# A second set of attention buffers for batches 1 and 3, their projections in other PSUM banks, value products as a chain of their own, and a new fixed order

### What does this kernel compute?

```python
x = x + L0_attn(ln(x))     # gated linear attention: 16 heads of 8x8 state, a scan over the 1024 tokens
x = x + L0_ffn(ln(x))      # 8 experts, best 2, hidden 352
x = x + L1_attn(ln(x))     # conv of 3 taps, silu, selective scan with 16 states, gate, output product
x = x + L1_ffn(ln(x))      # 8 experts, best 2, hidden 128, and a shared expert of 256

# attention, per token
lam = clip(sigmoid(decay) * (1 + 0.2 * sigmoid(tanh(x@cs1 + b1) @ cs2 + b2)), 0, 0.9995)
state = state * lam + k * v          # per head, 8x8
y = sum_over_e(q * state);  out = y @ Wo
```

### What does the change do?

Batches 1 and 3 get their norm, k, q, decay and hidden buffers in `arena_c` (batches 0, 2 and 4 to 7 stay in `arena_a`; the hidden buffer of batches 0 to 3 moves too), and the turns and projections of batches 1 to 3 go to banks 4 and 5. Their norm waits for the last output sum of the batch two before; the first state-space norm waits for the last sum of batch 3. Value products leave chain A for a chain `t`. The taps move within `arena_c`. Three waits are added on VectorE between batches for the rings of `kv`, `S` and `qs`. `ORDER` is replaced as a whole: it keeps its 4944 letters; the last output sum of the first eight batches stands at letter 166 to 2777 before and nearly the same after, and the first state-space step moves from letter 205 to 650.

```diff
-            return steps + [("a_value", b, k) for k in range(VK)]
+            return steps
+            "t": [("a_value", b, k) for b in range(B) for k in range(VK)],
...
+        early = 64 + 2 * E * P
+        proj_a.append([arena_c[:, early + i * T:early + (i + 1) * T] for i in range(4)])
+        late = (RDA + RR) * T + 2 * E * R["B"]
+        hid_a.append(arena_c[0:DH, late:late + T])
...
+        EARLY = 4
+        normA, kT, qT, lam = ([proj_a[int(b < EARLY and b % 2 == 1)][i] for b in range(B)] for i in range(4))
+        hid = [hid_a[int(b < EARLY)] for b in range(B)]
...
+        SPARE_BANKS = {s: [(C_BANKS if s == "C" or 0 < b < EARLY else A_BANKS) for b in range(B)] for s in "AC"}
...
-                return [(f"A{b}.{n}{h}", A_BANKS[h], "a_act")]
+                return [(f"A{b}.{n}{h}", SPARE_BANKS["A"][b][h], "a_act")]
...
-                if b:
-                    U.wait_filled(wt, f"{s}{b - 1}.o{NH - 1}")
+                before_it = b - 2 if s == "A" and 0 < b < EARLY else b - 1
+                if before_it >= 0:
+                    U.wait_filled(wt, f"{s}{before_it}.o{NH - 1}")
+                if s == "C" and b == 0:
+                    U.wait_filled(wt, f"A{EARLY - 1}.o{NH - 1}")
...
+                elif b:
+                    wt.wait_ge(a_scanned.sem, a_scanned.at(b - 1, last_in(k, 2) + 1))
```

More of the change, by code:

```diff
@@ L74 @@
 ORDER = (
[L75 to L119, removed]
@@ L120 @@
-    "GQIFJZIFOGFOGQJFQOIGOFGIJOGFFQQIFOGJOGFIOIGIFQOOFOIJGIJFJOFIGIQJOIQIQOJQJQJQQJQJQGQQ"
+    "AAAAAAAAAAAAAAAAAAAAWAWAAAAAPWWWtAoWstoqksototssqoqwksoqqttwktsokwqtkwswtwoqstowqsoqswotkkwsttoqwttkwwwtqosw"
+    "soqwAswoWsqqwAoAAAsqqAWAwWAWAAAAAPAAAAAPAAAAAttAAotkPsoqPoPwkPsqsottqwsPoPsotkwqttkqoPwPksoswPttswqqosotqsko"
+    "wqwsotkqwqotswsoqPwqWsPtwqtPoAAwotswsqwAWqPkPwwAAAPWAAwAAPAPAWPAAXAAAXAAAtXoAPAXoAXAAXtkkssoXqoPtqWkstwPottK"
+    "swwktXwqoqtRkskPwttoRtkPwsqXwoPsKqostoqsPwqoqXPsPotwsXwRPqwqtoseokqMwLTtsMosRqKoTULUMqLtVwUTwVNsAUeRqsUPSKqe"
@@ new lines @@
+    "ZTMwRURALwwUAAKALZVNUTULwMeVKUVVTLVUAUPSAMAAPNKUPLPATVZLAAZUeXNPUAAUMPXSeRAAAXLVAAAAALVAPAPVUNAUVoXLSRKtZUUs"
+    "toLVsqTURNMVotUsUTkUXtPLVLKMqkoPwswKVkeKLTqXXUPtMqoPsUtRwkUostqweoRLwkZVStLsUtPNUkXVosoLqwqkXsXtKPUMPtoTVZqo"
+    "swCLqVtUPwNqostwsTUowkesqqVLPXMZRVUwotPsAqoqUSswLLoeeZPtwPSMNPqRPKSAtwUwULTwsqVwUVAUwAANSPKAUALRPTPZKAVNULMP"
+    "PUZeVSRLAPTGGUVPMPPAGPNAGLeSAGSUPZPLPPAeNATPGPURAVMZUKPAALNAAPAeAKUVLUAASRTVZPUAeKMAtVLXeRoVTNUUUVtZLVMRoLsN"
+    "UKsqoSVRZtUqsNkosUkGqVRtLwTZtXMGwTUotSULUqteXkwLsoTVtoVUKUwtXLsTowkewqVMqsUskNMoqtCskULVqMwoKVUokqetUsXLwtCX"
@@ new lines @@
+    "kLRLVCCUCCKZCCXCtCoLsCSUXCCUqXCoCsKXstXCoqCXKwSCostCCwSXCCNCCLqCCCsCAZVCeCwotTCqNSwMAbVZwwXsLUqUCdqwXAANVqRw"
+    "wdcbTAXAxhwUxAeAApPXMAAxdAAAcXAPAUbALZbAhAAAAUAApcbLUeVddctNyZhxLAtPyPTKpddhMbcRSVeRUZNTobKkxLyVocctpkMhLxRU"
+    "pssyPoXhseqtoUNVUPxPtbZVTLRPeUKMyRPobsxVphSkqLUSwdtPVxNPcdPZTUbLyUMKkUhVwePodSRbKpqPSZLeGNpwPdUcysqkLVLMhoUs"
+    "tZVNkMqTxURVtoesKxhTVTVLqUULLbwNGUSMwktpcUUUoRstTyoMqsKwstUySVqoVSRcdZpTKkbtheUsqwLoyVpxtURewNNcqwtdLoVecUwL"
+    "shoKUsRbqVZxwqUTVdNthSNZowMwKsLsLtMZLUeGqURoSGUbyUVKdxBpwqySLTUbUVSqcUAMRSVLRTZsVpewNyqALhUxdSwwAGcKUpZyNLAZ"
@@ new lines @@
+    "wAPPKhLAAVAAMPAeAPpULyTUUVAPxhUVRMeAcUGPTLVUPLApTGPNyCAMVPMVPCKCGPUCCSUCALPPeLPUPCKNLVZUUPCCeRCACTCVZAPCPCML"
+    "CCXCULCACAPSAVAACCCKCtPKRPTCCCCXAAoXCSCCsCNCbMPXXktPobsZCoqUVeCNtVLcXLRVUUZUsXqXewPxoXxULqXoXhdXZXxXbsPVRStK"
+    "SUkNtqoPVNtMdeLXebTcplhdvuubxcXkXsKwblvccZUNRTpwPZhtspUyxwXnhybboddqLkMUqVTxdVKLnUtUsKLyhVeULNVeacUtxRokwppo"
+    "hSsMdZSqVqoRkdtcbsUVpkoXUswLKxhLsPpTeNdTMtRcMLoSckbUZLhVyteMVUUTwPxywZPwpqxyVhNUKLUUNPoqtLyUbVZPpxRhRKdVdwdL"
+    "SPNRZsSSyUGUtsGqcoGTPMUPtpUbqTVdseKeLLNMVchopxbZUSytLTUVwcxRbNhBUUKwysVoVhLvTLpuMqwRqlcvxesAGuyhKlUbepdyRqTZ"
@@ new lines @@
+    "UNGcAUwVnMwbnVdaqyeRUwKSLUNZUpdcLxhyLcwLGpUVMxSyVLZUSZKhVNpTRUeyCUACCLMKSGLVRCUeCwAAZVUNMTCGALUVKUALTCGNAACC"
+    "VMUCZeULLPVCZVNAPCUCULTCUTUAUVSPTMRRPLMGVCUKKCMSPLVVCRPCUCACTLPCPMSUCUPPKeGPCPCPVPKLUKUeLCPCPNCCCPCCPCVGCPVN"
+    "ZUZSLNTVeULXRbZcXLAbRdCUSNAUxSAMeKcVebxUdRXdAAULXXhSAXXAchATpPbMpXAAxctZSAAVNotKTPLUZhUXAVsVLUUdoxMLbyyUeNhL"
+    "bVZRexdXyKtdepPsRqkVpuoblcLZcthxlUNoutbbvVxyPhlSdNsPcddXueZopqdwyuqPXnnlTKvXcpxvUkkhMsPhyaxbpPnbkyPPkthSvXse"
+    "LqdcxUowSKLKPUSMbpncXwahTVXPUeXPSPXwstqRNXtcUpVRGxodUbwhVLocbksdyTRLKPykwNZqRSpcMxBVZetMsKpxLhRGTVedMLUbcTUU"
@@ new lines @@
+    "TqLpGdtKKoRNyhTdSsqbGMoRyNeSUtZVwyVxpcZNKsTTxhUeoKNtMRypqVcKxheewMqyRZGVpRSUTUoLyKkGKNhVwyLpSRMesVwtSCMeSCLq"
+    "sGRoTZqCNsSKRLtCKGZeLoCeGwUCZwDtsTMNUMwUZVNZtqoCLswTMqwwCULqTeGCCCwoCCGGVCeRVsCCKqNMwPLSCCVPTGSZCCMKPCKPCCPC"
+    "UCPCLUSCPePGCCLVCPGPCPVPSGCNGPPZCNRPPCZZbdRNeGPTcSNMTUxGcPGNMbKZRVRTdLKPhbMxUTMLXehVxbTddhXLeeZRpLMUVSZKpcSR"
+    "NPVcUKXVSbMNeULZpXTyxLhPpZyTXUNbxXMXNVdxXdZPcLShXUbPpePucPVXKdhpbXXcXSydxXehbXpxbcXNXXdyybKyXPxPPxydhZNpGybc"
+    "bxPSvducSlPSyclhxulcnpbZnydShpvuvhBpdRyTbRRxcTahcnvbdpUhUxpylhMxdRcGVcLMGdTnUUaKyLMULMypKVZeNheUxPRSpRhLyLTp"
@@ new lines @@
+    "VyCKVLGCCUCNCCVSVCCeVTZUMLRUUNCUCUCTSCLUeUVCKVLZGCCCCVUMRPNCCLCCZUCCNCLCCCZVCCCKeUTUCUNUMRVCTePKbLCMZUGCcVUL"
+    "bGcxVKPSNULULdRxdMTbbVULLeUKhVGGpTSUPLdcVyxhUdeRbKNMRZTZNdMLbeSVxpLPZSPhUPUyLPVcKbSyxURcULPpUMhxVGdepbcddKGV"
+    "VhpRTTNxSyeZhehUcbLcpUNbUyUxZTyVUKGhVLNBUdcMpUxcGPPRpVRUdybdUKSLGMyGVTPyueSbhLxKNypLGVNVhpxZhxvLdhcdZcTbplub"
+    "bMlMPPUvxVpUcPyRUhKRnyxPZenLxcPRdddpLPbUyLMcTVLUhVVUMcaepTTLUUNLUhyVulyKVZSupxhlvNGpMRSyCPUCvCCCCZLNLZVUUnCM"
+    "nTVCeeUSaPKUNCLCCVCSSCUCGZPCCLPXKCCUVCCCCXCCPCCCNCLCeCCKVKXCCUPbCbcULdXxdXcXhXdybXXVxXcSXdbXpSddxhyehXXpdbpX"
@@ new lines @@
+    "cPxPhPXbcZxpdybPhXxcyhyeSpcupXNdbcKPZbKPSxhubplvxcXhbPpcPvxKPhybulexhGPvRdGyppRlcPdlxeRyucnRydeTbexdRbMhGTUv"
+    "MyhLnLUTpMTLycaMpddVxUnKcVKhabpxneRbZThyMLKRVZcVSNpLUPNUVNZxPhMZyTpKNBRcxZLGRMGGSeKyNdTULVhZVpUyNTUeNyCMTCSL"
+    "CCNeVRUZCMLTGMNZMKRSeCTVKSSUGCSZPRCPVPUCCGRGKLMTRCKeVCLKSGUCRPTGZMLSNCTCeKMPCeCRPCPTNeUSPKZMVCPGGNPUCCPPLGLP"
+    "PPCRCZBeVGUSCSCCLCCNPTZCVVCCTMNUMRCPCLPKbXXPZecVRludZdeCblNMvxcKuKbcLbhpevTKdeNRcbXcxUdLTMVZeSUnlXXhSpblxhSu"
+    "XKKpXXdnuXVyybSXXxZNXedbaNdvTdLyXhxhUXxceynUXcyveXydhpbZpxhxpXMcKnXbyacKxSpdhpVLdNcbhpVXcxbhSxdhpdZRebcyyNxR"
@@ new lines @@
+    "ZTRUGTTGbUpMdhxyphdScNRVKSbcMpKRMVxehcbSULLTKVZVRLMLMNZUypcGxTZhyNyypURdMLTxyKZhZVRGULeNGKNMMpSCyRCeTZCVeLLC"
+    "SMUNTSCRMRSeUTCVCZVCTeKCSNUTCKCUNCSCCZCCPNLMCVLRZTNTRUVMCCKMZCCCPLCKRCGCPVUULeCMSZCTeNCTRPKCCSULCePVMCbNcCRV"
+    "CbKPLUVbGVuPxLPZGlSxvdNhhSdeuRcbpPKGPePTNxZPPRGphPMyNGTGdKSPPUxlyGPGZdcKPdXbKyTGdhbMUpRLdSPevZBTGVnGeeMcxLRc"
+    "SbehKKnaXpVcMbTUVXMLGpZyXxNXcbhuZxNuvellhpNvXUXxSdcKSZbXLpLVyXXnxhZacpbynySVXSSUcxSNGGNdhZbKdydGbyRTxyRphpdR"
+    "hUccMexybhTppxxdeVdURGeKcLTcUhNbdGGGbhTRppKceMVMxRdyLNyyUcTMeSNZTLVyZMLhxSNGpRKKVKeRZMUMTUySRheLNpRKVZCeZCCL"
@@ L121 @@
+    "CMVNCELVZUTUSMVTeELRZNTEUMNeEUESEEuVLVSTvLuEKlvZlNUNGMEGSZEVaGenZnuLTvvNGSuEUSGnFVEnlJaFMNFJlJQOFZGOGFJOJQFO"
+    "FOJFQOJLGSRIQFKeOJFIQOFJOOFOFOFSSQZQJQIIOJFQIJIQIJQQOFJGQOJQJIQQIOIIIGGGQGGGGGGIIIIG"
 )
@@ L237, in build @@
         arena_a = sb("arena_a", [P, 8 * T])
-        normA = arena_a[:, 0:T]
-        kT, qT, lam = (arena_a[:, i * T:(i + 1) * T] for i in (1, 2, 3))
+        proj_a = [[arena_a[:, i * T:(i + 1) * T] for i in range(4)]]
         kv = arena_a[:, 4 * T:5 * T].rearrange("p (r n) -> p r n", n=HW)
-        hid = arena_a[0:DH, 4 * T:5 * T]
+        hid_a = [arena_a[0:DH, 4 * T:5 * T]]
         at = 5 * T
@@ L281, in build @@
         normC, xs = hb[:, 0, :], hb[:, 3, :]
-        taps = hb[:, 1, 0:3 * D].rearrange("p (i d) -> p i d", d=D)
+        early = 64 + 2 * E * P
+        proj_a.append([arena_c[:, early + i * T:early + (i + 1) * T] for i in range(4)])
+        late = (RDA + RR) * T + 2 * E * R["B"]
+        hid_a.append(arena_c[0:DH, late:late + T])
+        assert early + 4 * T <= (RDA + RR) * T and late + T + 3 * D <= (RDA + RR + 2 * RB + 3) * T
+        taps = arena_c[:, late + T:late + T + 3 * D].rearrange("p (i d) -> p i d", d=D)
+        EARLY = 4
+        normA, kT, qT, lam = ([proj_a[int(b < EARLY and b % 2 == 1)][i] for b in range(B)] for i in range(4))
+        hid = [hid_a[int(b < EARLY)] for b in range(B)]
         sp_abs, sp_log, bc_f = dA[:, 0, :], dA[:, 1, :], dA[0:BC, 2, :]
-        NORMED = {"A": normA, "C": normC}
+        NORMED = {"A": normA, "C": [normC] * B}
+        SPARE_BANKS = {s: [(C_BANKS if s == "C" or 0 < b < EARLY else A_BANKS) for b in range(B)] for s in "AC"}
         xnT = sb("xnT", [P, T])
@@ L509, in added_up, with last_in @@
             return f"A{b}.o{h}" if f == EF - 1 else f"A{b}.m{k}"
+        def last_in(k, ring):
+            return max(j for j in range(VK) if j % ring == k % ring)
         ups_so_far = [0]
@@ L520, in fills @@
                 s, b, h = args
-                return [(f"{s}{b}.ln{h}", A_BANKS[h] if s == "A" else C_BANKS[h], "a_act" if s == "A" else "c_act")]
+                return [(f"{s}{b}.ln{h}", SPARE_BANKS[s][b][h], "a_act" if s == "A" else "c_act")]
             if name == "a_in":
                 b, n, h = args
```

(42 more changed lines are left out.)

### What does the profiler show before the change?

The page is one execution under the profiler, slowest core; times in us unless marked ns, Lnnn a source line. Parts: engine busy times, 40 slices in busy tenths (PEclk is TensorE's granted clock), DMA queues, the critical chain, the costliest instruction groups (busy, mean ns, idle before and its releaser), DMA issues.

```text
span 1691.5 us, 28754 instructions
## 1 busy us (share of the span) xinstructions
PE 1368.8 (81%) x9192; PEld 921.5 (54%) x9192; DVE 1357.3 (80%) x2194; ACT 945.0 (56%) x1667; POOL 922.5 (55%) x544
## 2 busy tenths in 40 slices
PE   6777999998899859988796578789577766857688
PEld 2453778765676546765564436556335532544365
DVE  6897887889997969859994987689699588667946
ACT  2313455467657736676546665675655763576551
POOL 1104041872732873638788768610588567754676
PEclk9997999999999989998998689899889987978899
DMA  8903365858984858878887878998588779887953
GB/s 273 255 17 100 107 184 165 208 172 284 276 248 140 265 180 282 244 209 267 238 220 172 244 238 227 296 294 286 167 267 233 166 212 280 215 222 213 290 124 69
DMA packets 293903, 361.56 MB, mean 214 GB/s; under 512 B 33753, under 2 KB 234361, under 8 KB 293497
## 3 DMA queue, kind: packets, MB, share of 16 engines
q1 hardware_dynamic: 251512, 328.12, 63.4%
q0 software_dynamic: 42240, 31.61, 10.4%
HBM read 306.09 MB, written 55.50 MB: 214 GB/s over the span
## 4 chain that ended last, share of the span: by engine, by line
issue 13%; PE 12%; DVE 7%; DMA 6%; POOL 6%; ACT 5%; SPq 2%; POOLq 0%; DVEq 0%; ACTq 0%
POOL x L883 4%; DMA arena_c<-bc_rows 2%; DMA xg<-rows 2%; PE bank L988 2%; POOL rows L864 2%; PE bank L1095 1%; DMA x<-outs,slot_idx 1%; PE bank L1115 1%; DVE arena_c L1505 1%; DVE arena_c L1519 1%; PE bank L1060 1%; DVE arena_c L1514 1%; DMA rows<-xrow,slot_idx 1%; PE bank L1035 1%; PE bank L1104 1%
## 5 line engine op out<-in xcount | busy, mean ns | idle before, releaser
L883 POOL DMA_INDIRECT x<-outs,slot_idx x240 | 478.8, 1995 | 178.7 <-issue 86.9
L864 POOL DMA_INDIRECT rows<-xrow,slot_idx x240 | 358.9, 1495 | 243.8 <-ACT xrow L1224 92.4
L988 PE MATMUL bank<-arena_c,ident 128*128 128x512 f32 x512 | 274.3, 666 | 70.9 <-DVE arena_c L1505 70.8
L1519 DVE TENSOR_TENSOR_SCAN arena_c<-arena_c 128x1024 f32<-128x1024 f32 x128 | 295.4, 2309 | 0.9
L906 PE MATMUL bank<-xT_ring,mix 128*128 128x128 f16 (+1 forms) x1296 | 244.6, 226 | 51.6 <-DVE mix L1689 16.1
L908 PE MATMUL bank<-xT_ring,mix 128*128 128x128 f16 (+1 forms) x1296 | 244.1, 226 | 0.0
L907 PE MATMUL bank<-xT_ring,mix 128*128 128x128 f16 (+1 forms) x1296 | 244.0, 226 | 0.0
L1060 PE MATMUL bank<-mix 128*128 128x128 f32 (+1 forms) x1296 | 182.3, 285 | 34.6 <-ACT yrow L1322 24.6
L1060 PEld LDWEIGHTS bank<-mix 128*128 128x128 f32 (+1 forms) x1296 | 166.1, 197 | 69.9 <-issue 64.4
L906 PEld LDWEIGHTS bank<-xT_ring,mix 128*128 128x128 f16 (+1 forms) x1296 | 140.5, 108 | 95.8 <-issue 66.6
L988 PEld LDWEIGHTS bank<-arena_c,ident 128*128 128x128 f32 x512 | 98.6, 211 | 169.4 <-DVE arena_c L1505 87.5
(11 more groups left out here) (225 smaller groups left out, 2330.9 us busy)
## 6 DMA issues: line engine op xcount, KB each, us to landing
arena_c<-bc_rows SPq DMA_DIRECT2D x256, 512.0 KB, 5.8
mix<-weights_B SPq DMA_DIRECT2D x168, 352.0 KB
mix<-weights_B SPq DMA_DIRECT2D x168, 192.0 KB
xg<-rows SPq DMA_DIRECT2D x156, 129.0 KB, 4.1
outs<-yrow SPq DMA_DIRECT2D x156, 128.0 KB
mix<-weights_D SPq DMA_DIRECT2D x144, 128.0 KB
mix<-weights_D SPq DMA_DIRECT2D x144, 64.0 KB
rows<-mix SPq DMA_DIRECT2D x3, 2580.0 KB, 14.1
```

Of the source, the lines that this page charges most:

```text
L864: pool.indirect_dma_start(out=xs_d[q % ROW_SETS], out_offset=bass.IndirectOffsetOnAxis(ap=slot_idx[:, q % RJ, c, j:j + 1], axis=0), in_=xr ...
L883: pool.indirect_dma_start(out=x[:, b, j, :], out_offset=None, in_=y_d[q], in_offset=bass.IndirectOffsetOnAxis(ap=slot_idx[:, q % RJ, c, i ...
L988: last = pe.matmul(bank[C_BANKS[h]][:], ident[:], half(hb[:, n % RR, :], h), start=(n == 0), stop=(n == NS - 1))
L1519: dve.tensor_tensor_scan(hb[:, n % RR, :], dA[:, n % RDA, :], hb[:, n % RR, :], 0.0, ALU.mult, ALU.add).then_inc(c_scan.sem, 1)
```

### What were the times without the change?

| what | before |
|---|---|
| median of 3 runs | 1686.48 us (1677.24 to 1687.58) |
| the profiled execution, its span | 1693.6 us, 1691.5 us |
| mean granted TensorE clock | 0.921 |
| TensorE matmul busy | 1368.8 us (81%) |
| VectorE busy | 1357.3 us (80%) |
| ScalarE busy | 945.0 us (56%) |
| GpSimd busy | 922.5 us (55%) |
| value products, 256 matmuls (L939) | 147.8 us, idle before them 32.0 us, mostly until VectorE's product with k (L1457) |
| chain that ended last | issue 13%, TensorE 12%, VectorE 7%, DMA 6%, GpSimd 6%, ScalarE 5% |

### Did it help?

The kernel now needs 0.93% more time.

The changed kernel takes 1704.73 us (median of 13 runs, 1694.18 to 1709.31) against 1688.09 us before (13 runs beside it): ratio 1.0093, 95% interval [1.0074, 1.0111]. It is slower by 0.9%, about 16.6 us. The forecast was 1673 us, 1650 to 1697.

The account below looks back on a forecast made before the run. From 80 to 160 us neither TensorE nor VectorE was full; they wait for each other. Removing 13 us of VectorE's waits, with the reordered tail as zero, give or take 15 us, gave 1686 - 13, about 1673 us, range 1650 to 1697.

Parts of the forecast that it names:

- The change frees the early attention: Early attention: batches 1 to 3 start without the handover, removing about 13 of VectorE's 19.3 us of waits.
- the bank stays single: Attention value products: TensorE waits 24.7 us for VectorE to empty their one shared bank; this ping-pong remains inside a batch.
- The later part is only reordered, which counts as zero: The tail, with experts and gathers: only reordered, counted as zero with some 15 us uncertainty either way.
- The strongest way to the other side: After 500 us: one badly placed expert block delays GpSimd's scatters and gathers; early gain lost and 15 us more, about 1702 us.
- within 1%: Whole kernel: time within 1% of before, chance 0.46, against 0.42 for faster and 0.12 for slower by over 1%.
- The state space's start now depends on batch 3: State space's start: its new dependence on batch 3 was named within the slower case of about 1702 us.

### Why was the prediction wrong?

**The main cause.** The kernel became 16.6 us slower because its order behind the first 300 us was replaced. With the new buffers and banks, the new order up to 300 us and that of before behind it, the kernel took 1684.7 us; with the new order throughout, 1704.7 us. Of these 20 us (17 by the ratios to the kernel before, 0.9990 and 1.0093), 11.5 to 13.8 belong to the order between 300 and 430 us, where putting back that of before brought 1691.0 us. Putting it back only from 300 to 375 us, the entry into the state space, already brought 1694.0 us.

**"The change frees the early attention": right, but sized three times too large.** The prediction took 13 us from VectorE's 15.0 us of waits for value products and 4.3 us for the decay. Those were totals up to 500 us; up to 300 us, which is as far as the four batches concerned reach, they were 8.9 and 3.9. They became 7.7 and 0.9, 4.2 us less, and the last output sum of batch 3 came 4.1 us earlier. Most of the decay's wait went and most of the value products' stayed; this fits second buffers beside a single PSUM bank, though no run gave the value products a second bank. The prediction said itself that the bank stays single, and still counted two thirds of both. In the time of the whole kernel the gain is not clear of the noise: with the new order up to 300 us and that of before behind it, the time was 0.9990 [0.9965, 1.0016] of before, where the forecast gain would be 0.992.

**"The later part is only reordered, which counts as zero": this is the step that failed.** It was counted as nothing, give or take 15 us; the order behind 300 us measured 20 us by the medians, 17 by the ratios. A new order isn't neutral because it has the same instructions. Every engine emits in that one order and cannot pass a step that isn't ready, so what counts is which steps stand between a result and its reader. The order of before had the state space's first statistics start at 338.0 us and gave TensorE value products, output sums and an expert block to do until the turns, the transposes of the normed rows, at 347.0 us. In the new one two more value products on VectorE and the preparation of the conv weights, formerly done between 110 and 209 us, stood ahead of the statistics, which began at 343.7 us. TensorE had only one expert step to do before the turns, and its weights came late. It stopped at 342.3 us and stood idle 4.6 us, its clock granted at 0.79 and 0.70 of full from 340 to 360 us. The turns ended at 351.9 instead of 348.1 us, and the first state-space scan started 6 us later than before although the attention had been ahead. With the order of before from 300 to 375 us TensorE had no such hole, and the scan started at 375.0 us instead of 382.4. Which single step of that stretch does it no run shows: none moved the statistics alone without a new wait.

**Which late input was it?** The one behind the named one. TensorE's wait of 4.6 us was put down to an expert block's weights, held up in SyncE's queue behind two other loads. They came at 346.9 us; the state space's norm, for which TensorE then waited another 0.4 us, let it go on only at 348.8. With the load moved ahead, the time was 1698.5 us, 1.0082 [1.0053, 1.0110], not told apart from the change, and TensorE waited 5.8 us in the same place for the norm. With the norm's steps ahead as well, they met the gather that writes their rows, and a hole of 6.3 us opened at 330 us instead (1701.8 us). Of the orders tried, only the whole stretch of that of before closed it. The Trainium skill, "Perfetto Trace Analysis", section "Optimization Strategy", advises to find what an engine's gap waits for and to make those dependencies start sooner. Here the first run of that kind removed the named wait and not the gap, and the second moved the gap to 330 us.

**The clock adds to such a hole, but less than it seems.** Behind the idle time a value product took TensorE 1.92 us instead of 1.02. The eight turns took 3.08 us instead of 1.04, but they went at the pace of ScalarE's norm, which takes 3.19 us in both kernels. Of the 6.0 us by which the first scan was late, 3.8 were there when the turns ended; the low clock and an expert step that now stands behind the turns come into the rest. The Trainium skill, "TensorE: Matmul & The Clock Gate", section "HAM oscillation — how this bites in real kernels", describes a kernel in which the wait of TensorE for a transfer brings its clock down, and which pays for this again after every such wait. The trace agrees at this place, with 0.70 granted from 350 to 360 us and 1.00 in the same 10 us before the change. With the weight load moved ahead the wait was for the norm and not for a transfer, and the clock fell as well, to 0.70 from 340 to 350 us.

**"The strongest way to the other side": the right sign, and close in size by luck.** It named a badly placed expert block after 500 us and late scatters and gathers on GpSimd, 1702 us. Most of the loss came earlier, between 300 and 430 us, through VectorE, ScalarE and TensorE; a badly placed expert weight load was seen there, but moving it gave nothing that can be told from noise. Late gathers behind 500 us are not excluded: GpSimd's idle time before its gathers rose from 178.7 to 212.1 us over the whole kernel, and whether that costs time is open. A slowdown of 0.9% still lies inside "within 1%", to which the prediction gave 0.46; what failed is the range, which ended at 1697 us. It was narrow beside an order that differs in 4440 of its 4944 places.

**"The state space's start now depends on batch 3": not what bound.** The last sum of batch 3 ended at 276.1 us; the norm that waits for it ran at 348 us.

**The structure.** With the new buffers, banks and waits and the order of before, the kernel took 1691.6 us, 1.0036 [1.0002, 1.0071]. Whether that is a real cost of some microseconds, say from the three added waits, stays open; with its own early order the same structure took 1684.7 us. Ahead of the new rest, the new early order gained nothing that can be seen: 1704.7 us, and 1703.4 us (4 runs) with the early order of before in its place. Why the lag grows from 6 to 12.6 us between 382 and 428 us, and what in the order behind 430 us costs the 4 to 9 us that the medians and ratios suggest, is open.
